# The fourth distance store moved to the sync queue between two loads, and one pair load split in two

## The diff under test

The sync queue now issues, in this order: first pair load, fourth store, second pair load, then, after both stores of the second half have landed, lane 4 (the fifth), lane 5 and the fourth pair. ScalarE's queue issues no store here. The sweep waits for loads ahead of steps 0, 4, 8, 10 and 12. A lane load reads 8 x 32 rows of 128 floats, where a pair load reads 16 x 32 rows of 130.

```diff
+FIRST_LANES = (0, 2, 4, 5, 6)
...
-        pair_in = [sem(f"pair_in_{m}") for m in range(PAIRS)]
+        lanes_in = {lane: sem(f"lanes_in_{lane}") for lane in FIRST_LANES}
...
+        def lane_load(lane):
+
+            m, n = lane // NEIGHBOURS, lane % NEIGHBOURS
+            first = m // HALF_PAIRS * D_HALF + m % HALF_PAIRS * LANE_COLS * D_TOKEN + LAG + n * (D_PROBLEM // 2 + LAG)
+            src = bass.AP(dist_dram.tensor, first, [[D_PROBLEM, PROBLEMS], [D_TOKEN, LANE_COLS], [1, P]])
+            return Dk[m + n * APART:P:SLOT, 1:LANE_COLS + 1, LAG * lane:LAG * lane + P], src
...
             sp.wait_ge(cleared, 2)
-            for m in range(PAIRS):
-                sp.wait_ge(dist_stored[m // HALF_PAIRS], 16 * DIRS)
-                sp.dma_start(*pair_load(m)).then_inc(pair_in[m], 16)
+            sp.wait_ge(dist_stored[0], 16 * DIRS)
+            sp.dma_start(*pair_load(0)).then_inc(lanes_in[0], 16)
+            last = HALVES * DIRS - 1
+            sp.wait_ge(dist_ready, 2 * (last + 1))
+            sp.dma_start(*dist_store(last)).then_inc(dist_stored[last // DIRS], 16)
+            sp.dma_start(*pair_load(1)).then_inc(lanes_in[2], 16)
+            sp.wait_ge(dist_stored[1], 16 * DIRS)
+            sp.dma_start(*lane_load(4)).then_inc(lanes_in[4], 16)
+            sp.dma_start(*lane_load(5)).then_inc(lanes_in[5], 16)
+            sp.dma_start(*pair_load(3)).then_inc(lanes_in[6], 16)
...
-            last = HALVES * DIRS - 1
-            sc.wait_ge(dist_ready, 2 * (last + 1))
-            sc.dma_start(*dist_store(last)).then_inc(dist_stored[last // DIRS], 16)
...
-                if t % (NEIGHBOURS * LAG) == 0 and t // (NEIGHBOURS * LAG) < PAIRS:
-                    dve.wait_ge(pair_in[t // (NEIGHBOURS * LAG)], 16)
+                if t % LAG == 0 and t // LAG in FIRST_LANES:
+                    dve.wait_ge(lanes_in[t // LAG], 16)
```

More of the change, by code:

```diff
@@ L483, in _ @@
             sp.wait_ge(cleared, 2)
-            for m in range(PAIRS):
-                sp.wait_ge(dist_stored[m // HALF_PAIRS], 16 * DIRS)
-                sp.dma_start(*pair_load(m)).then_inc(pair_in[m], 16)
+            sp.wait_ge(dist_stored[0], 16 * DIRS)
[8 more added lines that the diff above has]
+            sp.dma_start(*pair_load(3)).then_inc(lanes_in[6], 16)
             sp.dma_start(xnT[meeting, 0, 0:2 * ROWS], const_meet).then_inc(table_in, 16)
-            for m in range(PAIRS):
-                sp.wait_ge(pair_in[m], 16)
+            for lane in FIRST_LANES:
+                sp.wait_ge(lanes_in[lane], 16)
             sp.dma_start(c16[:], const16).then_inc(c16_in, 16)
```

## The program it belongs to

```python
def _pairwise_euclidean(a, b):
    aa = jnp.sum(a * a, axis=-1)[:, None]
    bb = jnp.sum(b * b, axis=-1)[None, :]
    return jnp.sqrt(jnp.maximum(aa + bb - 2.0 * (a @ b.T), 0.0))
...
# cost: R[i, j] = D[i, j] + min(R[i-1, j], R[i, j-1], R[i-1, j-1])
# then a walk back from the last corner, and a scatter of the rows of `small` along the path
...
x = x + jnp.tanh(g_xattn[0]) * _L0_xattn_ref(ctx_1024, _layernorm(x, axis=-1))
x = x + jnp.tanh(g_ffn[0]) * _L0_ffn_ref(_layernorm(x, axis=-1), ...)
```

## Baseline

| | before |
|---|---|
| median of 3 runs | 239.34 us (238.88 to 239.49) |
| profiled execution | 238.33 us, span 236.5 us |
| PE busy | 202.1 us (85%) |
| DVE (VectorE) busy | 197.0 us (83%) |
| ACT (ScalarE) busy | 125.0 us (53%) |
| sweep's scans (L887) | 142 x 227 ns, 5.1 us idle ahead of them, 5.0 on `Dk<-dist_dram` |
| mean granted TensorE clock | 0.957 |

### Its profile

The page is one execution under the profiler, slowest core; times in us unless marked ns, Lnnn a source line. Parts: engine busy times, 40 slices in busy tenths (PEclk is TensorE's granted clock), DMA queues, the critical chain, the costliest instruction groups (busy, mean ns, idle before and its releaser), DMA issues.

```text
span 236.5 us, 3389 instructions
## 1 busy us (share of the span) xinstructions
PE 202.1 (85%) x889; PEld 140.4 (59%) x889; DVE 197.0 (83%) x876; ACT 125.0 (53%) x221; POOL 35.5 (15%) x28
## 2 busy tenths in 40 slices
PE   7960667937887789989899999997998999999995
PEld 2850454625454558543355668675785688878874
DVE  5855798999999996995797886997699997999983
ACT  2650333687766544799200687874343565556650
POOL 8000000000000000006700100033432220222430
PEclk9997785996899999999999999999999999999999
DMA  6046699411121212000000000014477121311101
GB/s 245 5 139 149 150 404 368 137 48 59 40 68 33 69 35 72 17 3 0 1 0 0 3 0 0 1 55 131 146 207 182 42 91 63 119 44 44 54 37 44
DMA packets 14100, 19.56 MB, mean 83 GB/s; under 512 B 1722, under 2 KB 9466, under 8 KB 13826
## 3 DMA queue, kind: packets, MB, share of 16 engines
q1 hardware_dynamic: 13106, 18.42, 24.8%
q10 hardware_dynamic: 976, 0.93, 1.2%
HBM read 15.45 MB, written 3.87 MB: 82 GB/s over the span
## 4 chain that ended last, share of the span: by engine, by line
DVE 41%; PE 37%; DMA 7%; issue 7%; ACT 6%; DVEq 0%; ACTq 0%
DVE ring L887 10%; DVE mring L882 7%; PE bank L1332 7%; DVE mring L880 7%; PE bank L1334 7%; PE bank L1333 7%; DVE act_lo L1082 4%; DVE act L1067 4%; PE bank L1162 3%; DMA dist_dram<-DT 2%; PE bank L1315 2%; ACT signs L699 2%; DMA Dk<-dist_dram 2%; PE bank L1172 2%; PE bank L1316 2%
## 5 line engine op out<-in xcount | busy, mean ns | idle before, releaser
L1228 PE MATMUL bank<-ring,c 128*128 128x256 f32 (+2 forms) x80 | 27.9, 435 | 21.9 <-DVE ring L887 21.9
L744 ACT ACTIVATE silu<-bank 128x512 f32<-128x512 f32 x42 | 25.0, 598 | 28.7 <-PE bank L1334 28.7
L644 ACT ACTIVATE K<-bank,c 128x256 f16<-128x256 f32 (+2 forms) x40 | 17.6, 509 | 36.8 <-PE bank L1229 36.7
L1067 DVE TENSOR_TENSOR act<-silu,bank 128x512 f32<-128x512 f32 x42 | 28.7, 685 | 9.3 <-ACT silu L744 7.0
L887 DVE TENSOR_TENSOR_SCAN ring<-mring,Dk 128x33 f32<-128x33 f32 x142 | 32.2, 227 | 5.1 <-DMA Dk<-dist_dram 5.0
L1228 PEld LDWEIGHTS bank<-ring,c 128*128 128x128 f32 x80 | 15.1, 214 | 32.4 <-DVE ring L887 30.9
L1332 PE MATMUL bank<-xT_hi,gu_hi 128*128 128x512 f32 x82 | 32.9, 401 | 0.9 <-DVE act L1067 0.9
L1082 DVE TENSOR_TENSOR act_lo<-act,act_hi 128x512 fp32r<-128x512 f32 x42 | 33.1, 791 | 0.2 <-issue 0.2
L1333 PE MATMUL bank<-xT_lo,gu_hi 128*128 128x512 f32 x82 | 32.4, 396 | 0.0
L1334 PE MATMUL bank<-xT_hi,gu_lo 128*128 128x512 f32 x82 | 32.4, 395 | 0.0
L880 DVE TENSOR_TENSOR mring<-ring 128x32 f32<-128x32 f32 x142 | 27.4, 193 | 5.9
(11 more groups left out here) (199 smaller groups left out, 354.7 us busy)
## 6 DMA issues: line engine op xcount, KB each, us to landing
score_wide<-score_dram SPq DMA_DIRECT2D x16, 256.0 KB, 3.3
gu_w<-w_gu SPq DMA_DIRECT2D x1, 2688.0 KB, 11.6
sign_dram<-K SPq DMA_DIRECT2D x16, 128.0 KB, 1.7
dn_w<-w_down SPq DMA_DIRECT2D x1, 1344.0 KB, 14.9
score_mix<-score_dram SPq DMA_DIRECT2D x8, 160.0 KB, 3.3
Dk<-dist_dram SPq DMA_DIRECT2D x4, 260.0 KB, 4.5
masks<-sign_dram SPq DMA_DIRECT2D x15, 64.0 KB
dist_dram<-DT SPq DMA_DIRECT2D x3, 264.0 KB, 2.8
```

Of the source, the lines that this page charges most:

```text
L744: nc.scalar.activation(silu[:, v % 2, :], bank[v % 2][:], ACT.Silu).then_inc(silu_ready, 1)
L1067: product = nc.vector.tensor_tensor(out=act[:, v % 2, :], in0=silu[:, v % 2, :], in1=bank[2 + v % 2][:], op=ALU.mult)
L1228: mm(dst, orderly, left, start=True, stop=False)
```

## Expected

Bound by the distances' way through DRAM; store 0.6 us earlier and half-size lane load 0.4 us sooner bring the ninth step a gain of 1.0 us, so 239.3 - 1.0 = 238.3 us, range 237.8 to 239.5.

## On the chip

Slower: a run takes 0.6% more time than it did.

| | before | after |
|---|---|---|
| median | 238.9 us (238.43 to 239.49, 12 runs) | 240.3 us (239.69 to 241.99, 12 runs) |
| ratio, 95% interval | | 1.006 [1.0037, 1.0084] |
| profiled execution, span | 238.33 us, 236.5 us | 241.99 us, 240.1 us |

The change makes the kernel slower by 1.4 us. The profiled execution of after is the slowest of its 12 runs: its first pair load was issued at 18.04 and not at 15.90, 2.14 us later, ahead of anything that the change touches.

The account below looks back on a forecast made before the run.

Parts of the forecast that it names:

- Where the path runs: Alignment sweep on VectorE: the chain that ends last, so time taken from its ninth-step stop comes off the end nearly whole.
- The store lands 0.6 us earlier: Fourth store, no longer shared with the second pair load: lands about 0.6 us earlier, near 21.1.
- Half of the data lands 0.4 us sooner: Fifth lane's load ahead of the ninth step: half the pair load's data, priced at 0.4 us off its 3.84.
- The sixth lane and the last pair just arrive: Loads behind the fifth lane's: needed 1.0 and 2.0 us later in the sweep, they should just arrive.
- The way to slower: Store lands after 5.01 us, second load 0.5 us late, half-engine lane load delays last pair: 240.0 us; slower 0.11.

Follow-up runs that it names:

- its repeat: Kernel before with only the third pair load's source described as 8 problems x 2 lanes, same bytes and packets in one load: 238.19 us, ratio 1.0007 [0.9988, 1.0026].

## Afterwards

### Why the prediction was wrong

Forecast were 238.3 us and a gain of 1.0 (from 239.3, the median of 3 runs); the kernel went from 238.9 to 240.3 us (12 runs each), ratio 1.006 [1.0037, 1.0084].

**The main cause.** The sixth and the last two lanes arrive late because the pair load of 16 partitions was cut into two lane loads of 8, which one half of the DMA engines has to carry. With that split alone the kernel took 239.8 us, 1.0049 [1.0036, 1.0063] of before, and with the store's move alone 238.5 us, 1.0002 [0.9993, 1.0012]. With the whole change, but the pair cut by columns into two loads on 16 partitions each, it took 238.74 us, 1.0018 [1.0006, 1.0031]. A lane load runs on 8 of the 16 DMA engines: its semaphore rises in eight late steps where a pair load's rises in 16, and the short packets that come beside the data are as many for two lane loads as for one pair load (1722 in the kernel with the split alone and before), while two loads on 16 partitions have 16 more (1738). The Trainium skill (DMA: Bandwidth & Descriptors, section Why a DMA increments its semaphore by 16 and not by 1) says that a DMA from such a queue runs on at most 16 engines, and on the largest number that divides the slowest dimension of both sides; by that rule, 8 for a lane load and 16 for a pair load, the packet counts and the semaphore's steps agree. The sixth lane's load, issued 0.68 us after the fifth's, was waited for until 2.10 us after it in the kernel with the split alone (25.83 and 27.93), so the two don't run side by side on different halves. The last pair load lands on one half of the engines 3.97 to 4.51 us after its issue, as before (3.90 to 4.63), and on the half that carries the lane loads after 5.15 to 5.84. From the issue of the first of these loads to the landing of the last it was 5.20 us before and 7.14 in the changed kernel. The thirteenth step came 12.72 us after the first load's issue in the changed kernel and 12.71 with the split alone; before the change, in its repeat, with the store moved alone and with the cut by columns it came after 11.32 to 11.78.

**Where the path runs: right.** The sweep waits for these loads and what it loses goes to the end nearly whole. 1.07 us were lost by the thirteenth step, and the medians differ by 1.4; from the first load's issue to the last scan of the sweep it was 76.0 us before and 77.1 after, and to the end of the span 220.6 and 222.1. What the remaining 0.3 us are wasn't taken apart; the runs of the kernel before alone spread over 1.1 us.

**The store lands 0.6 us earlier: wrong.** The estimate was that a store with only one load beside it gives back what the second load took. It landed 4.82 us after its issue, before 5.01. With the store moved alone it was 5.13, and with no second load behind it at all 4.81; the kernel before, run again, had 4.61. So there was nothing of the second load's to get back, and the 0.2 us are within what repeats differ by. Why this store takes about 5 us, where the three others took 2.8 in the median, stays open.

**Half of the data lands 0.4 us sooner: wrong in sign in the kernel with the whole change; with the store's 0.6 it made up the whole forecast gain.** The fifth lane's load took 4.11 us there, the whole pair 3.86. With the split alone it took 4.04. The 256 rows of a lane load on 8 engines are 32 for each, and so are the 512 of a pair load on 16. Cut by columns, so that all 16 engines carry it, half of the data did land sooner, 2.85 us after its issue where the whole pair took 3.84.

**The sixth lane and the last pair just arrive: wrong, and here the loss is.** They were put at nothing: each was to arrive just as the sweep came to it. But a lane load has as many rows for each of its eight engines as a pair load for each of 16, and the loads on the same engines land one after the other. In the changed kernel the sixth lane held the sweep for 0.83 us and the last pair for 0.19. With the split alone the sixth held it for 1.08 us.

**The way to slower: half right.** The prediction, which gave slower a chance of 0.11, also named a lane load on half of the engines and with it a late last pair, and came to 240.0 us for what measured 240.3. These two steps are what happened. The other part of that sum did not: the second pair load was to come 0.5 us late, and the fifth step, which waits for it, came 2.02 us after the first in the changed kernel, 2.04 before. So the nearness of 240.0 is in part luck. The size was at hand before any run: the edit gives the load 8 in its slowest dimension where the other has 16.

### What to carry to other kernels

When a transfer is cut to have its first part sooner, cut it along a dimension that leaves the slowest one at 16. In this kernel the first half landed 2.85 us after its issue when the cut left 16 partitions, and after 4.0 to 4.1 when it left 8; the whole took 3.84. The profile's short packets tell the two apart: 16 more for each load on 16 partitions, 8 for one on 8. Price the transfers behind the cut too, for they wait for the same engines. And before a store is moved to get it out of another transfer's way, ask by a run which transfer it is that slows it.

### What the runs showed of the hardware

- The issue of one DMA on the sync queue is not a constant. Behind a pair load the store's issue took 1.27 us in the changed kernel and 0.61 with the store moved alone; the second pair load's took 1.59 us with the split alone and 0.62 before.
- TensorE was slow for a while with no trace of it in the granted clock. In the profiled execution of the changed kernel the input landed 0.58 us later (3.78 us against 3.20), TensorE stood idle for 0.67 us instead of 0.17, and its next four matmuls took 2.05 us instead of 1.16, with a granted clock of 1.00 in the rows from 7 to 9 and 9 to 11 us of both kernels, the level of 2.4 GHz. What makes it so isn't settled here; it lies ahead of the first load, by which that execution was 2.14 us late. Timeline, 0 to 11 us, of before:

```profile
6.50 1.16 PE L1172 MATMUL bank<-ctxsq,ones 128*128 128x256 f32 x4 [0.17 <-ACT ctxsq L614]
```

and of after:

```profile
7.00 2.05 PE L1184 MATMUL bank<-ctxsq,ones 128*128 128x256 f32 x4 [0.67 <-ACT ctxsq L629]
```
